# Retention scored by quads of heads, and an earlier choice of experts for the second half of the tokens

**Profiler page.** How to read it: one execution, slowest core, us unless ns; L and a number is a source line. 1 busy time by engine, 2 the same in 40 slices (tenths; PEclk the granted TensorE clock), 3 DMA queues, 4 the chain that set the end, 5 groups by cost and what they waited for, 6 DMA issues and landing times.

```text
span 1706.1 us, 31380 instructions
## 1 busy us (share of the span) xinstructions
PE 1354.8 (79%) x10776; PEld 1039.4 (61%) x10776; DVE 1091.9 (64%) x2282; ACT 999.6 (59%) x1837; POOL 883.7 (52%) x716
## 2 busy tenths in 40 slices
PE   4835999939997799999999998673699954989900
PEld 4624877728776566666666665552587743877700
DVE  7614867626787688888777775860476723677832
ACT  1514678828875477777777776151467843878700
POOL 2673004863662388887555556367200574255476
PEclk9967999969999699999999999585799986999965
DMA  9411245536652545544444441011114542566422
GB/s 302 130 63 54 79 151 175 192 103 191 198 181 68 182 144 166 166 144 150 137 150 139 136 137 39 5 36 53 61 39 136 191 148 76 188 189 198 131 74 69
DMA packets 230590, 220.55 MB, mean 129 GB/s; under 512 B 32032, under 2 KB 173856, under 8 KB 230432
## 3 DMA queue, kind: packets, MB, share of 16 engines
q1 hardware_dynamic: 171808, 163.99, 30.0%
q0 software_dynamic: 16384, 33.59, 7.1%
q10 hardware_dynamic: 42240, 20.98, 4.1%
HBM read 81.96 MB, written 85.98 MB: 98 GB/s over the span
## 4 chain that ended last, share of the span: by engine, by line
PE 37%; issue 8%; ACT 7%; another core or an unknown queue 6%; DVE 6%; POOL 3%; ACTq 1%; DMA 0%; POOLq 0%; DVEq 0%
PE psum L1055 5%; PE psum L1036 5%; PE psum L1070 3%; PE psum L373 3%; PE psum L375 2%; PE psum L392 2%; PE psum L394 2%; PE psum L374 2%; PE psum L393 2%; ACT ret_absed L1205 2%; PE psum L1110 2%; POOL ring L866 2%; ACT ffn_h L496 1%; DVE ret_f L1319 1%
## 5 line engine op out<-in xcount | busy, mean ns | idle before, releaser
L854 POOL DMA_INDIRECT x_slots<-ffn_xn,slot x256 | 277.6, 1085 | 346.1 <-DVE slot L729 269.3
L866 POOL DMA_INDIRECT ring<-y_slots,slot x256 | 274.3, 1071 | 232.9 <-DMA y_slots<-ffn_y_rows 99.0
L790 DVE TENSOR_TENSOR ffn_h_lo<-ffn_h,ffn_h_hi 128x1024 fp32r<-128x1024 f32 x224 | 274.5, 1226 | 7.7
L780 DVE TENSOR_TENSOR ffn_x_lo<-psum,ffn_x_hi 128x512 fp32r<-128x512 f32 x112 | 77.3, 690 | 248.8 <-ACT ffn_x_hi L469 170.8
L496 ACT ACTIVATE ffn_h<-psum,ffn_bias_up 128x512 f32<-128x512 f32 (+1 forms) x384 | 215.2, 615 | 31.2 <-PE psum L375 18.0
L788 DVE CAST ffn_h_hi<-ffn_h 128x1024 fp32r<-128x1024 f32 x224 | 154.6, 690 | 104.5 <-remote 65.4
L1465 POOL TENSOR_TENSOR ret_ssum<-ret_ssum,ret_power 128x32 f32<-128x32 f32 x32 | 174.3, 5446 | 43.2 <-DVE ret_ssum L1373 43.0
L1349 DVE TENSOR_TENSOR ret_masked<-psum,ret_mask 128x512 f32<-128x512 f32 x256 | 174.5, 682 | 32.7 <-PE psum L1036 18.2
L1205 ACT ACTIVATE ret_absed<-ret_masked 128x1536 f32<-128x1536 f32 x128 | 191.0, 1492 | 1.5 <-ACT ret_masked L1199 0.4
L1199 ACT ACTIVATE ret_masked<-psum 128x256 f32<-128x256 f32 x256 | 97.8, 383 | 111.6 <-DVE ret_masked L1349 107.8
L1036 PE MATMUL psum<-ret_qk 32*128 32x128 f32 (+1 forms) x1024 | 128.1, 329 | 8.8 <-ACT ret_masked L1199 3.7
(11 more groups left out here) (205 smaller groups left out, 3444.8 us busy)
## 6 DMA issues: line engine op xcount, KB each, us to landing
qk_copies<-ret_parts SPq DMA_DIRECT2D x128, 256.0 KB
ret_qk<-qk_copies SPq DMA_DIRECT2D x32, 1024.0 KB
ffn_xj<-x_slots SPq DMA_DIRECT2D x80, 256.0 KB
y_slots<-ffn_y_rows ACTq DMA_DIRECT2D x80, 256.0 KB
ffn_w_up<-w_hi SPq DMA_DIRECT2D x64, 256.0 KB
ffn_w_up<-w_lo SPq DMA_DIRECT2D x64, 256.0 KB
x_slots<-ffn_y_rows SPq DMA_DIRECT2D x40, 256.0 KB, 4.3
ffn_again_w_up<-w_hi SPq DMA_DIRECT2D x32, 256.0 KB
```

Of the source, the lines that this page charges most:

```text
L790: dve.tensor_tensor(h_lo[s][:], buf[:], h_hi[s][:].bitcast(F32), ALU.subtract).then_inc(lo_done, 1)
L854: pool.indirect_dma_start(m["x_slot_rows"][half], slots_of(half, k), xn[:, half * HALF + k // 2, :], None)\
L866: pool.indirect_dma_start(ring[:, k % G_RING, :], None, m["y_slot_rows"][half], slots_of(half, k % BLOCKS))\
```

**Old kernel.**

| what | value |
| --- | --- |
| median of 3 runs | 1738.62 us (1737.3 to 1756.43) |
| profiled execution | 1707.14 us |
| span of its profile | 1706.1 us, mean granted clock 0.893 |
| TensorE busy | 1354.8 us (79%) |
| VectorE busy | 1091.9 us (64%) |
| ScalarE busy | 999.6 us (59%) |
| GpSimd busy | 883.7 us (52%) |
| weight loads of TensorE | 1039.4 us (61%) |

**Task.**

```python
def ffn(x):                       # 8192 tokens, 128 channels, 8 experts, hidden size 512
    shared = gelu(x @ Wfc_s + bfc_s) @ Wproj_s + bproj_s
    probs = softmax(x @ Wr)
    top_p, top_i = top_k(probs, 2)          # two experts for a token
    top_p = top_p / sum(top_p)
    routed = sum over the two experts e of top_p[e] * (gelu(x @ Wfc[e] + bfc[e]) @ Wproj[e] + bproj[e])
    return shared + routed

def retention(x):                 # 32 sequences of 256 tokens, 16 heads, q and k of 8, v of 16
    q, k = split(x @ W_qk + b_qk)
    v = x @ W_v + b_v
    scores = (q @ k.T) * mask               # causal mask with decay, for each head
    denom = clip(abs(scores).sum(-1), 1.0, 50000.0)
    ret = (scores / denom) @ v
    ret = ret * rsqrt(mean(ret * ret, -1) + EPS)
    return ((x @ W_g + b_g) * ret) @ W_o + b_o

x = x + 0.5 * ffn(layernorm(x))
x = x + retention(layernorm(x))
x = x + 0.5 * ffn(layernorm(x))
```

**Modification.** In the retention, one call of `scores` now writes a quad of heads (eight matmuls, all four banks) where it wrote a pair (four matmuls, two banks); VectorE and ScalarE still work by pairs, two at a time. The order of the other pieces is new on every engine: `add_up` of a quad stands one quad later, `turn_sums` moves to the start of the second sequence after its own, the normalisation (`norm_denominator`, `norm_power`) goes with it, `take_r` stands last in ScalarE's sequence, and there are three gate buffers instead of two. In the expert layers, the second half's choice starts at job 10 instead of 12, its counting at job 12 instead of 15 and its placing at job 14 instead of 17; its scratch space lies in the gathers' ring and in `xf[1]`, so it no longer waits for the first half's scatters. Layer 0 runs all 16 shared jobs ahead of the routed ones, where three came last; layer 1 keeps 13 ahead.

```diff
@@ -45,9 +45,9 @@
 ROUTE, PLACE = 12, 42
 HALF_TILES = TILES // 2
 UP_SETS, STAGES = 3, 3
-TURN_AT, SPLIT_AT, COUNT_AT, PLACE_AT = 1, 1, 15, 17
-ROUTING_STEPS = {12: 4, 13: 5, 14: 5, 16: 1, 18: 12, 19: 12, 20: 12}
-SHARED_FIRST = (13, 13)
+TURN_AT, SPLIT_AT, COUNT_AT, PLACE_AT = 1, 1, 12, 14
+ROUTING_STEPS = {10: 6, 11: 8, 13: 1, 15: 12, 16: 12, 17: 12}
+SHARED_FIRST = (16, 13)
 CAUSAL = 3 * P
 ROW = 2 * HID
 
...
@@ -554,11 +553,18 @@
         dve.memset(y_rows[:], 0.0).then_inc(preset, 2)
         dve.wait_ge(loaded_small, 48)
 
+    def third(q, i):
+
+        if q % 2 == 0:
+            return big_even[:, i * JOB:(i + 1) * JOB]
+        lent = ring[:].rearrange("p g c -> p (g c)")
+        return lent[:, i * JOB:(i + 1) * JOB] if i < 2 else xf[1][:]
+
     def chosen_of(q):
-        return (big_odd if q % 2 else big_even)[:, 0:JOB].rearrange("p (e c) -> p e c", e=NE)
+        return third(q, 0).rearrange("p (e c) -> p e c", e=NE)
 
     def ahead_of(q):
-        return (big_odd if q % 2 else big_even)[0:BLOCKS, JOB:2 * JOB].rearrange("p (e c) -> p e c", e=NE)
+        return third(q, 1)[0:BLOCKS, :].rearrange("p (e c) -> p e c", e=NE)
 
     def row_stats(dve, layer, t):
 
...
@@ -588,18 +594,17 @@
 
         layer, half = q // 2, q % 2
         base = PLACE * q
-        big = big_odd if half else big_even
-        chosen, ahead = chosen_of(q), ahead_of(q)
-        equal, key = (big[:, 2 * JOB + i * HALF * NE:2 * JOB + (i + 1) * HALF * NE].rearrange("p (n e) -> p n e", e=NE) for i in range(2))
-        slot_part = big[:, 2 * JOB:3 * JOB].rearrange("p (e c) -> p e c", e=NE)
-        beyond = big[:, JOB:2 * JOB].rearrange("p (e c) -> p e c", e=NE)
-        passed = big[:, 3 * JOB:3 * JOB + NE * MOST].rearrange("p (n m) -> p n m", m=MOST)
-        ended = big[:, 3 * JOB + NE * MOST:3 * JOB + NE * MOST + 2 * ENTRIES * NE].rearrange("p (j w e) -> p j w e", w=2, e=NE)
+        chosen, ahead, work = chosen_of(q), ahead_of(q), third(q, 2)
+        equal, key = (work[:, i * HALF * NE:(i + 1) * HALF * NE].rearrange("p (n e) -> p n e", e=NE) for i in range(2))
+        slot_part = work.rearrange("p (e c) -> p e c", e=NE)
+        beyond = third(q, 1).rearrange("p (e c) -> p e c", e=NE)
+        passed = work[:, 0:NE * MOST].rearrange("p (n m) -> p n m", m=MOST)
+        ended = work[:, NE * MOST:NE * MOST + 2 * ENTRIES * NE].rearrange("p (j w e) -> p j w e", w=2, e=NE)
         wide = [P, HALF, NE]
         iota = const[:, C_IOTA:C_IOTA + NE].unsqueeze(1).to_broadcast(wide)
         if half:
-            dve.wait_ge(scattered[0], norms_over(layer)["scattered"])
-            dve.wait_ge(x_turned, norms_over(layer)["turned"])
+            if layer:
+                dve.wait_ge(combined, gathers(layer, 0)[0])
             dve.wait_ge(slots_done, q)
         else:
             dve.memset(ones[:], 1.0)
...
@@ -911,7 +916,7 @@
     veps = sb("veps", [P, TB])
     rstd = sb("rstd", [P, TB])
     qk = [sb(f"qk{i}", [P, QUADS, 2, SEQ], F32R) for i in range(2)]
-    gates = [sb(f"gates{i}", [P, TB, VB]) for i in range(2)]
+    gates = [sb(f"gates{i}", [P, TB, VB]) for i in range(3)]
     masked = [sb(f"masked{i}", [P, 4, CAUSAL]) for i in range(QUADS)]
     absed = [sb(f"absed{i}", [P, 4, CAUSAL]) for i in range(A_RING)]
     r_sb = [sb(f"r_sb{i}", [P, TB * VB]) for i in range(2)]
...
@@ -973,7 +978,7 @@
                 sp.dma_start(m["qk_copies"][:, copy], src[:, of_q:of_k + 1:of_k - of_q, :]).then_inc(qk_spread, 16)
             sp.wait_ge(qk_spread, 64 * (b + 1))
             if after(b, 1):
-                sp.wait_ge(scored, PAIRS * (b - 1))
+                sp.wait_ge(scored, QUADS * (b - 1))
             sp.dma_start(qk[par][:].bitcast(F32).rearrange("p g k t -> p g (k t)"), m["qk_rows"]).then_inc(qk_loaded, 16)
 
         for b in range(seqs):
@@ -983,10 +988,10 @@
         def turn(b):
 
             pe.wait_ge(xn_done, TB * (b + 1))
-            if isinstance(b, int) and b == 1:
-                pe.wait_ge(g_done, 1)
+            if b == 2:
+                pe.wait_ge(f_done, 2)
             elif not first(b):
-                pe.wait_ge(g_done, b - 1)
+                pe.wait_ge(g_done, max(b - 1, 1))
             for j in range(TB):
                 last = pe.transpose(p_ps[:, 0, j * P:(j + 1) * P], xn[:, j, :], ident)
             last.then_inc(xn_turned, 1)
...
@@ -1022,17 +1027,16 @@
             pe.wait_ge(v_done, b + 1)
             project_rows(par, slice(VB, 2 * VB), g_projected)
 
-        def scores(b, par, p):
-            if p == 0:
+        def scores(b, par, g):
+            if g == 0:
                 pe.wait_ge(qk_loaded, 16 * (b + 1))
-            if not first(b) or p >= 2:
-                pe.wait_ge(off_done, PAIRS * b + p - 1)
+            if not first(b) or g:
+                pe.wait_ge(off_done, PAIRS * b + 2 * g)
             for block_of_k in (1, 0):
-                for i in range(2):
-                    g, j = (2 * p + i) // 4, (2 * p + i) % 4
+                for j in range(4):
                     rows = slice(32 * j, 32 * j + 32)
                     q, k = qk[par][rows, g, 0, block_of_k * P:SEQ], qk[par][rows, g, 1, block_of_k * P:(block_of_k + 1) * P]
-                    out = s_ps[:, p % 2, i, P:SEQ] if block_of_k else s_ps[:, p % 2, i, SEQ:2 * SEQ]
+                    out = s_ps[:, j // 2, j % 2, P:SEQ] if block_of_k else s_ps[:, j // 2, j % 2, SEQ:2 * SEQ]
                     last = pe.matmul(out, k, q, start=True, stop=True)
             last.then_inc(scored, 1)
 
@@ -1076,6 +1080,8 @@
             pe.wait_ge(r_evicted, b + 1)
             if after(b, 1):
                 pe.wait_ge(x_updated, b - 1)
+            elif not first(b):
+                pe.wait_ge(norm_step, 1)
             for j in range(TB):
                 for k in range(VB // P):
                     last = pe.transpose(t_ps[:, j * VB + k * P:j * VB + (k + 1) * P],
...
@@ -1112,45 +1118,37 @@
             last.then_inc(out_done, 1)
 
         def sequence(b, par):
-            for p in range(PAIRS):
-                if p < PAIRS - 1:
-                    scores(b, par, p + 1)
-                elif before_end(b, 1):
-                    scores(b + 1, 1 - par, 0)
-                if p == 0:
-                    if not first(b):
-                        add_up(b - 1, 2)
-                    if after(b, 2):
-                        turn_gated(b - 3, 1 - par)
-                if p == 1:
-                    if before_end(b, 2):
-                        turn(b + 2)
-                    if not first(b):
-                        mix(b - 1, 1 - par, 1, 0)
-                if p == 2 and not first(b):
-                    mix(b - 1, 1 - par, 1, 1)
-                    add_up(b - 1, 3)
-                if p == 3:
-                    if after(b, 2):
-                        project_out(b - 3)
-                    if before_end(b, 2):
-                        project_qk(b + 2, par)
-                if p == 4:
-                    add_up(b, 0)
-                    if not first(b):
-                        turn_r(b - 1)
-                if p == 5:
-                    if before_end(b, 1):
-                        project_v(b + 1, 1 - par)
-                    add_up(b, 1)
-                if p == 6:
-                    mix(b, par, 0, 0)
-                    if not first(b):
-                        turn_sums(b - 1)
-                if p == 7:
-                    mix(b, par, 0, 1)
-                    if before_end(b, 1):
-                        project_g(b + 1, 1 - par)
+            if after(b, 1):
+                turn_sums(b - 2)
+            if before_end(b, 2):
+                turn(b + 2)
+            if not first(b):
+                add_up(b - 1, 3)
+                mix(b - 1, 1 - par, 1, 0)
+            scores(b, par, 1)
+            if after(b, 2):
+                turn_gated(b - 3, 1 - par)
+            if before_end(b, 2):
+                project_qk(b + 2, par)
+            add_up(b, 0)
+            if not first(b):
+                mix(b - 1, 1 - par, 1, 1)
+            scores(b, par, 2)
+            if after(b, 2):
+                project_out(b - 3)
+            if before_end(b, 1):
+                project_v(b + 1, 1 - par)
+            add_up(b, 1)
+            mix(b, par, 0, 0)
+            scores(b, par, 3)
+            if not first(b):
+                turn_r(b - 1)
+            if before_end(b, 1):
+                project_g(b + 1, 1 - par)
+            add_up(b, 2)
+            mix(b, par, 0, 1)
+            if before_end(b, 1):
+                scores(b + 1, 1 - par, 0)
 
         pe.wait_ge(preset, 3)
         pe.wait_ge(m["y_stored"], jobs_over)
...
@@ -1164,11 +1162,11 @@
         scores(0, 0, 0)
         for b in range(seqs):
             sequence(b, b % 2)
-        add_up(seqs - 1, 2)
-        turn_gated(seqs - 3, 1)
+        turn_sums(seqs - 2)
+        add_up(seqs - 1, 3)
         mix(seqs - 1, 1, 1, 0)
         mix(seqs - 1, 1, 1, 1)
-        add_up(seqs - 1, 3)
+        turn_gated(seqs - 3, 1)
```

(103 more changed lines are left out.)

**After the run.** Run time went up by 3.0%.

The change makes the kernel slower. Over ten runs each, the changed kernel takes 1762.97 us (1749.21 to 1773.38) and the kernel before 1737.96 us (1699.05 to 1771.2); the ratio is 1.0295, 95% interval 1.0221 to 1.0369. The profiled execution of the changed kernel took 1753.21 us; that of the kernel before, 1707.14 us, lies low in its spread.

The account below looks back on a forecast made before the run. It took TensorE's instruction stream as the limit in retention sequences without gathers, and scatters of half two as halting every engine in the expert layers. Sum: 1738.6 - 8 + 5, less about 6, gives 1730 us; range 1690 to 1758.

Parts of the forecast that it names:

- I expect the stop to keep its length: Expert layer 0, scatters of half two: every engine halts, 12.06 us busy of 40; the earlier choice moves this, not removes it.
- a wait of 27.9 us for the rows of the second half: Layer 0: TensorE waits 27.9 us for half two's rows; this wait was to go with the earlier choice.
- minus 6 us: Layer 0, scatters of half two: about 6 us less for the part of the stop that vanishes.
- a quad of scores: Retention: eight score matmuls at once cost about 0.6 us instead of 0.84 us, 0.96 us less per sequence, 31 us in all.
- the wait for the squares: Retention: the turn of the sums, now first in a sequence, waits for ScalarE's squares, costing 0.7 us of the 0.96 saved.
- 5 to 10 us: Retention: the net gain kept after most of the 31 us saved on scores returns as a wait.
- the first half: Retention's first half, where VectorE also combines: the wait takes back all of the 0.96 us saved per sequence.
- the last store and four gathers laid bare: End of layer 0: without three shared jobs there, the last store and four gathers are exposed, about 5 us more.

**Why the prediction was wrong.**

The kernel got slower because a series of 64 scatters, the one for the second half of the tokens in the first expert layer, now halts TensorE, VectorE and ScalarE. TensorE stood idle for 55.1 of the series' 83.0 us and issued 129 matmuls. Before, it had issued 368 and been idle for 25.7 of 95.3 us, nearly all of it a wait for that half's rows at the end of the series. When every fifth scatter of this one series was made to wait for TensorE to reach the next job, the changed kernel took 1726.5 us instead of 1763.0 us, less than the 1742.0 us of the kernel before in that comparison.

**The forecast.** I said 1730 us, 0.67 for no change, with 1758 us as the upper end. It was 1763 us, and slower by over 2% had got a chance of 0.11.

**The step that failed: "I expect the stop to keep its length".** I took 40 us of the first layer, in which TensorE worked for 12.1 us, for a halt that the scatters cause, and counted a wait of 27.9 us for the rows of the second half beside it. The wait was to go and the halt to stay, less 6 us. In the trace before these are one stretch. TensorE ran at its full rate until 346.7 us and stood until 374.7 us, when the load of those rows had landed; from the first scatter to there it had waited "on issue" for 1.2 us in all. So this stop was the wait. It had no length of its own to keep, and it went as forecast. A halt then appeared in a series whose trace had shown none, and TensorE lost 29.4 us more there than before (55.1 against 25.7). The sum held minus 6 us for it. In the other three series of the two traces the loss was the same to within 2 us.

**How long a halt lasts.** The other series of the kernel before did show halts, with 41.0, 43.1 and 36.4 us lost in 84.5, 85.7 and 89.0 us, so a cost of this size could be read before the change. Nor is the length fixed. TensorE's longest stop often begins somewhere in the series and ends between 7 us before its last scatter and 10 us after it. Where GpSimd was made to wait in the middle of a series, three stops of 12 to 22 us ended 4.4 to 4.7 us after it had begun to wait. So much of a halt's length is what is left of the series when it begins; yet stops of up to 20 us also ended while the scatters went on, so their end is not all that ends one. Timed runs of that kernel from 1699 to 1771 us showed a spread too. A range that took this seriously would have reached further on both sides.

**How both edits to the expert layers count.** With all 16 shared jobs first as the only edit the ratio was 1.0167 (1.0022 to 1.0312), and with the earlier choice as the only edit 1.0123 (0.9997 to 1.0248), whose interval just touches no change. In both, TensorE lost 54 us in that series, and its last long stop began some 40 us into it, against some 70 us in the two kernels with neither edit. Both edits start the series closer to the first routed job. Whether this nearness brings the halt on, or only chance in each trace, is not settled: the second layer's second series, with the same code and the same place among the jobs, lost 36.4 us in the kernel before, and 56.3 us when only the retention was new. Why a halt sets in was not found.

**The retention: right sign, two terms mis-sized.** I wrote that a quad of scores would cost 0.6 us instead of 0.84 us. It cost 0.43 us until the next instruction, as much as a pair had: 0.41 us saved per quad instead of 0.24, 1.6 us per sequence. The new order also has fewer changes to and from the narrow score matmuls, 8 per sequence instead of 16; in all, TensorE's busy time per sequence fell from 15.14 to 12.49 us, and no run shows how much of the other 1.0 us these changes make. Against it stands the wait for the squares, foreseen at 0.7 us and measured at 1.23 us. The net is 1.56 us less per sequence without gathers. I had "5 to 10 us" for the stage; it was 12.5 us between the profiles, and the new retention alone gave a ratio of 0.9906 (0.9802 to 1.001). With gathers nothing was gained (15.68 against 15.34 us), as I had said of the first half. TensorE is busy for 13.3 of those 15.7 us, VectorE for 12.8 and GpSimd for 12.4; no engine is full, and which wait sets the pace there was not tested.

**The end of layer 0.** I gave 5 us for the last store and four gathers laid bare. From ScalarE's last eviction of a job's result (`ffn_xf`) to the first scores it took 22.8 us before (543.5 to 566.3) and 27.1 us after (588.6 to 615.7), 4.4 us more. That term held.

**The sum.** Layer 0 grew by 49.4 us: TensorE's idle time between 200 us and the end of the jobs went from 41 to 79 us, 4.4 us came at the end, and most of the rest is matmuls at a lower granted clock (0.66 in the series against 0.89). The retention gave back 12.5 us, and layer 1 took 9.2 us more. These are two single traces, and that of the kernel before lies low in its spread: the kernel with only a new retention, whose expert layers are the old ones, took 588.7 us to the first scores, 22.4 us more than the kernel before. So part of the 46.1 us between the profiles may be chance; the medians differ by 25 us.

**What the halts are worth.** With every fifth scatter of all four series made to wait for the next job, TensorE lost 52.8 us in them instead of 175.7 us, and the changed kernel took 1600.4 us. The kernel before with the same wait took 1614.6 us, on another chip, and lost 71 us in its four series. So with the halts cut down in both the change gains some 14 us instead of losing 25, and in these traces the gain is the retention's; the expert layers were 6 us slower even then.

**What to carry to other kernels.**

Look in the rows for stretches in which every engine idles "on issue" or "remote" while GpSimd issues transfers back to back: such a halt often lasts until the transfers pause or the series is over. Before calling a stop a halt, look at what ended it: here the longest stop of one series was a plain wait for rows, and a change that removes such a wait does not say what comes in its place. A wait that ties each few indirect transfers to the progress of the other engines made the series longer here (101 us instead of 83 us) and still took 9% off the kernel's time. And where runs of one kernel spread by 4%, read a forecast of "no change" from a single trace with care: the trace may show less of the halts than most runs have.

**What the runs showed of the hardware.**

Halts. In one of them matmuls without anything to wait for started 2.82, 2.20, 2.84, 2.81 and 3.49 us apart, and earlier in the same halt 1.40, 2.83, 2.10 and 2.80 us, nearly all close to multiples of 0.70 us; the other compute engines did little or nothing meanwhile. The granted clock was 0.50 from 300 to 340 us of the changed kernel, TensorE's lower level of 1.2 GHz, after TensorE had been busy for 7.4 of the 20 us before:

```profile
280.00:300.00 20.00, 7.42 (x35) 6.03 (x35) 0.00 (x0) 3.91 (x7) 15.21 (x16) 0.67 0.16 53
300.00:320.00 20.00, 3.83 (x7) 2.31 (x8) 0.69 (x1) 1.19 (x2) 15.12 (x17) 0.50 0.27 92
```

The transfers were not at their limit either, with DMA shares of 0.16 and 0.27. The starting pattern suggests that instructions reach the engines late, and that GpSimd's work on the scatters holds them up. The three stops that ended 4.4 to 4.7 us after GpSimd had been made to wait agree with the second; no run shows what in that work does it. A crowd of transfers is not needed: the first series of the kernel before lost 41.0 us at a mean DMA share of 0.17. The Trainium skill's page "Runtime: NRT & Kernel Launch" (Instruction fetch mechanics) says that engines refill their instruction memory in blocks of 16 KiB by a DMA queue of their own and that this is mostly hidden. The page of the profile agrees on the blocks for one instruction queue (86 transfers, 1.41 MB), while the other moved about 8 KB at a time (72 transfers, 0.59 MB). No such transfer ran between 290 and 340 us, so the refill itself is not shown to be what was late.

Narrow matmuls. Eight matmuls of 32 rows over four row groups took 0.50 us and let the next instruction start after 0.43 us; four over two row groups took 0.49 and 0.42 us. The Trainium skill's page "TensorEngine Tiling (Array Packing)" (Key Properties) says that tiles work independently and can run in parallel; the rows agree, and in this case the second four were free.
